# A vision block with routed experts on one core: two products of the shared expert moved ahead on VectorE, and table reads spread over three rounds on TensorE

## The chip, the cores and the metric

The kernel runs on one core of a Trainium2 chip. The metric is the time of one execution in device microseconds (us). Each engine of the core (TensorE, VectorE, ScalarE, GpSimd, SyncE) works through a list of instructions of its own, in order, and the lists meet only at semaphores. In the rows, PE is TensorE's array with its matmuls, PEld its weight loads, PEldq the sequencer that issues both, DVE is VectorE, ACT ScalarE, POOL GpSimd, and SP the engine that issues most DMAs. L957 is line 957 of the kernel before.

## The reference

Input is 64 images. A first layer embeds 196 patches of each, adds a class token and positions, and does an attention of 12 heads within the image; another class token is put in front, so that each image has 198 rows of 192 numbers. A second layer attends across the 64 images, position by position. The last layer is a mixture of experts, and that is where the change lies. For each row:

```
scores = softmax(x @ gate_w.T); the best 2 of 4 groups are kept, and in them the best 2 of 8 experts
ffn(x, W1, B1, W3, B3, W2, B2):
    h  = (x @ W1 + B1) * (x @ W3 + B3)
    xg = min(h[0::2], 7);  xl = clip(h[1::2], -7, 7)
    return (xg * sigmoid(1.702 * xg) * (xl + 1)) @ W2 + B2
out = x + ffn(x, shared weights) + sum over the chosen experts e of weight_e * ffn(x, weights of e)
```

## The kernel before, in words

All five engine programs are written out by hand: the order of the calls is the order of each engine's work. There are three stages.

**Images.** The first layer, one image after another; nothing of the change touches it.

**Groups.** The 12672 rows are cut into 99 tiles of 128, and 3 tiles are a group; there are 33 groups. A loop body called `turn(i)` stands in each engine's program; 32 turns are run, and each mixes two groups: the expert layer of group i (gate, shared expert, sending rows to the routed experts' slots) and the attention of group i+1. After the last turn, group 32's expert part is done alone. What the change concerns is the beginning of a turn:

- TensorE makes the gate's logits (L936) and then `shared_up(i)`: the first products of the shared expert for the tiles 0, 1 and 2, each 6 matmuls into bank 6, 7 and again 6 (L957). Tile 1 waits until VectorE has read the logits out of bank 7. Tile 2 reuses bank 6 and so waits for `s_hx`, the count of VectorE's products, to show that tile 0's product has been made. Then come the transposes of `heads_t(i+1)` (L833), each tile of which waits for VectorE's low parts, GpSimd's low parts and ScalarE's high parts of that tile.
- ScalarE copies half of each of the banks 6, 7, 6 to memory as it comes (`shared_up`, L1380), then makes the high parts of group i+1 (L1309), which wait for `unit_qk`, then the tanh of the shared expert (`shared_tanh`, L1385), which waits for the first limit, and then copies the transposed heads out of the banks (`heads_t`, L1315, L1320, L1324, and `heads_t_rest`, L1332), which the scores (L851) wait for.
- VectorE does, in `turn`: `gate_logits` (L1970, L1971); the last tile of `norms` (L1877); `scales`, a chain of small steps that makes reciprocal roots (L1883 to L1885, with L1675 to L1679); `unit_qk` (L1890, three tiles); `shared_product`, which for each tile waits for ScalarE's copy, multiplies it with the other half of the bank (L2028) and counts `s_hx`, and then applies the limits to all three tiles (L2033, L2034, L2036); `low_q`, the low parts (L1897, three tiles); `gate_groups` (L1976 to L1986); `shared_gated` (L2040); its share of the transposed heads (L1905); the row maxima (L1913). 
- GpSimd makes its low parts (L1569) from ScalarE's high parts.

**Experts.** 108 pairs of slot tiles, 12 to an iteration of a loop: iteration 0 stands ahead of it, 7 run in it, the last behind it. For pair q TensorE does in one round: `expert_up(q)` (12 matmuls, L1096, over the weights of the pair's experts, whose column offsets are read from a table into registers by `weights_at`, two reads to a pair, L1083), the transposes of pair q+2 and q-2 (L1077, L1106) and `expert_down(q-3)` (4 matmuls, L1115), which needs the offsets of pair q-3. Registers do not live across iterations, so the offsets of the three pairs before an iteration are read again at its head:

```
at = {}
if back:
    for r in range(-3, 0):
        at[r] = weights_at(first + r)
at[0] = weights_at(first)
```

ScalarE and VectorE turn each product into the input of the next, and GpSimd adds the result to memory by two indirect DMAs for each pair (L1626). When all have landed, SyncE copies the sum to the output.

Of the kernel before, what the change touches and what calls it, by code (L numbers as in the profile page):

```python
# [60 lines left out]
GT = 3  # L61
GROUPS = TILES // GT
# [44 lines left out]
def vit_block(nc, x, ident, base, pos, ln_w, ln_b, mean_w, keep, tri4, tri8, expand, w_map, w_qkv1, w_qkv2,  # L107
              logit, w_out, head_scale, gate_w, gate_b, w_up, w_down, b_down, h1_dram, out):
    with ExitStack() as ctx:
# [457 lines left out]
        def _(pe):  # L567
# [551 lines left out]
            def experts(i, front=True, back=True):  # L1119

                first = i * RING
                at = {}
                if back:
                    for r in range(-3, 0):
                        at[r] = weights_at(first + r)
                at[0] = weights_at(first)
                for r in range(RING):
                    q = first + r
                    expert_up(q, r, at[r], first=(not back and r < 2))
                    if r + 1 < RING:  # L1130
                        at[r + 1] = weights_at(q + 1)
                    if front or r < RING - 2:
                        turn_of = i + (1 if r < RING - 2 else 2)
                        rows_in_t(q + 2, (r + 2) % RING, turn_of * 32, first=False)
                    if back or r >= 2:
                        expert_rows_t(q - 2, (r - 2) % RING, first=(not back and r == 2))
                    if back or r >= 3:
                        expert_down(q - 3, (r - 3) % RING, at[r - 3], first=(not back and r == 3))
                return at
# [8 lines left out]
            at = experts(PAIRS // RING - 1, front=False)  # L1148
# [483 lines left out]
        def _(dve):  # L1632
# [388 lines left out]
                link(last)  # L2021
                dve.tensor_reduce(payload[:, par, :, 0:ROW + 1:ROW], slot_s[:, :, :, :], AX.X, ALU.add).then_inc(s_slot, 1)

            def shared_product(g):

                for u in range(GT):
                    dve.wait_ge(s_h1_copy, g * GT + (u + 1))
                    dve.tensor_tensor(hx_sh[:, u, :].rearrange("p (o n) -> p o n", o=2),  # L2028
                                      h1_sh[:, u, :].rearrange("p (o n) -> p o n", o=2), up_half(bank[6 + u % 2], 1),
                                      ALU.mult).then_inc(s_hx, 1)  # L2030
                dve.wait_ge(s_hx, g * GT + GT)
                gate, lin = hx_sh[:, :, 0:INNER], hx_sh[:, :, INNER:2 * INNER]
                dve.tensor_scalar(gate, gate, LIMIT, None, ALU.min).then_inc(s_xg, 1)  # L2033
                link(dve.tensor_scalar(lin, lin, 1.0, 1.0 - LIMIT, ALU.add, ALU.max))  # L2034
                dve.wait_ge(s_xg, g + 1)
                link(dve.scalar_tensor_tensor(out=lin, in0=lin, scalar=1.0 + LIMIT, in1=gate, op0=ALU.min, op1=ALU.mult))  # L2036
# [33 lines left out]
            def turn(i, par, front, landed):  # L2070
                gate_logits(i)
                norms(i + 1, (GT - 1,))
                scales(i + 1)
                unit_qk(i + 1)
                shared_product(i)
                low_q(i + 1)
                gate_groups(i)
                shared_gated(i)
                heads_t(i + 1)
                maxima(i + 1)  # L2080
                gate_experts(i)
                choose(i)
                place(i, par)
                divide(i + 1)
                if front:
                    rows(i + 2)
                down(i)
                residual(i + 1, 1 - par, landed)
                if front:
                    norms(i + 2, range(GT - 1))  # L2090
                input_low(i + 1)
# [13 lines left out]
            turn(GROUPS - 3, 0, True, 96 * ((GROUPS - 3) // 2))  # L2105
            turn(GROUPS - 2, 1, False, 96 * ((GROUPS - 1) // 2))
            gate_logits(GROUPS - 1)
            shared_product(GROUPS - 1)
            gate_groups(GROUPS - 1)
            shared_gated(GROUPS - 1)  # L2110
            gate_experts(GROUPS - 1)
# [175 lines left out]
```

## Time and profile before

| what | us |
|---|---|
| median of 3 runs | 4010.58 (4007.17 to 4012.34) |
| profiled execution, its own time | 4011.19 |
| span of its instructions | 4009.4 |
| image stage, from 0 | 1755.4 |
| group stage, 32 turns, from 1755.4 | 1729.3 |
| last group alone and the first rounds, to GpSimd's first add at 3541.7 | 57.0 |
| GpSimd's adds, first to last | 432.5 |
| output copy, from 3974.2 | 35.2 |

The stages were cut at the first instruction of the first turn on VectorE (the maxima of the logits, L1970, 1755.4) and of the last group (3484.7), and at GpSimd's first and last add. A row of the timeline is: start, duration, engine, line, operation, what is written from what is read, count of instructions merged into the row, and in brackets how long the engine had been idle before it and what released it. A row of a line's own view is: operation, count, shortest/median/longest duration in ns, first and last start in us. A row of stages is: the stretch, its length, busy time and count of PE, PEld, DVE, ACT and POOL, the mean granted clock of TensorE as a share of 2.4 GHz (0.5 is its other level, 1.2 GHz), the DMA engines' share and GB/s.

### The profile page before, as it was taken

The page shows a single profiled execution, that of the slowest core. Times are in us where ns is not written, and L with a number is a line of the kernel's source. Part 1 is how long each engine was busy: PE and PEld are TensorE (multiplying, and loading weights), DVE is VectorE, ACT ScalarE, POOL GpSimd, SP SyncE. Part 2 cuts the span into 40 slices and gives each one's busy share as a digit, 9 for nine tenths or more (in the row PEclk, how much of TensorE's full clock was granted, in tenths as well). Part 3 has the DMA queues.
Part 4 walks back from the last instruction along what each step waited for, and adds up shares of the span by engine and source line. Part 5 has one row for each costly group of instructions (what it writes and reads, how often), then busy time and mean ns, then how long its engine had stood idle before and what let it go on. Part 6 is the DMA issues. An engine that isn't in the chain of part 4 may idle for free.

```text
span 4009.4 us, 90078 instructions
## 1 busy us (share of the span) xinstructions
PE 3165.4 (79%) x28231; PEld 2631.4 (66%) x28232; DVE 2516.0 (63%) x8280; ACT 2003.4 (50%) x4990; POOL 821.1 (20%) x803
## 2 busy tenths in 40 slices
PE   6888989988999998777777777777777776678984
PEld 5677777777777777655555555555555555578884
DVE  4666666666666666556666666666666666556662
ACT  3455555555555555455444454544455545346653
POOL 1100000000000000111122122112122211257775
PEclk8999999999999999988878888888888888789997
DMA  2111111111100011010000000000000000056666
GB/s 69 42 30 30 30 30 30 30 30 30 30 29 26 29 29 30 18 34 20 20 24 24 24 24 18 18 24 24 24 24 21 21 18 24 29 101 99 99 97 145
DMA packets 138826, 150.45 MB, mean 38 GB/s; under 512 B 19634, under 2 KB 122050, under 8 KB 138473
## 3 DMA queue, kind: packets, MB, share of 16 engines
q1 hardware_dynamic: 96904, 107.12, 9.9%
q0 software_dynamic: 40608, 40.93, 6.6%
q14 instruction: 127, 1.03, 0.1%
q10 hardware_dynamic: 1152, 0.80, 0.1%
q8 instruction: 35, 0.57, 0.1%
HBM read 85.03 MB, written 73.47 MB: 40 GB/s over the span
## 4 chain that ended last, share of the span: by engine, by line
PE 53%; DVE 24%; issue 10%; ACT 10%; DVEq 1%; POOL 1%; SPq 0%; DMA 0%; POOLq 0%; ACTq 0%
PE bank L595 7%; PE bank L1096 6%; DVE row_max L1769 5%; PE bank L812 4%; PE bank L833 3%; PE bank L693 3%; PE bank L868 3%; ACT work L1343 3%; PE bank L699 2%; PE bank L621 2%; ACT work_r L1190 2%; PE bank L957 2%; PE bank L682 2%; PE bank L885 2%; PE bank L814 2%
## 5 line engine op out<-in xcount | busy, mean ns | idle before, releaser
L1208 ACT ACTIVATE work<-bank 99x396 f32<-99x396 f32 x768 | 346.9, 501 | 540.6 <-PE bank L699 539.8
L1769 DVE TENSOR_REDUCE row_max<-bank 99x2 bf16<-99x396 f32 x768 | 401.5, 564 | 112.2 <-PE bank L682 107.2
L1534 POOL TENSOR_TENSOR work_r<-work,work_r 99x384 fp32r<-99x384 f32 x128 | 110.1, 876 | 1461.1 <-ACT work_r L1190 1461.1
L1626 POOL DMA_INDIRECT acc<-work x216 | 337.5, 1562 | 125.3 <-ACT work L1477 68.1
L693 PE MATMUL bank<-work_r 128*99 128x396 f32 x768 | 318.1, 414 | 39.7 <-DVE row_max L1769 29.7
L833 PE MATMUL bank<-ident_sb,work_r 128*128 128x128 f32 x1188 | 220.8, 365 | 141.5 <-DVE work_r L1897 130.1
L682 PE MATMUL bank<-work_r 128*99 128x198 f32 x1536 | 262.7, 280 | 88.1 <-DVE row_max L1769 82.1
L833 PEld LDWEIGHTS bank<-ident_sb,work_r 128*128 128x128 f32 x1188 | 200.5, 195 | 170.2 <-issue 86.7
L1343 ACT ACTIVATE work<-bank 64x256 f32<-64x256 f32 x594 | 227.8, 383 | 149.2 <-PE bank L873 91.6
L1096 PE MATMUL bank<-w_up_hi,work_r 97*128 x864 | 266.9, 371 | 38.9 <-issue 38.3
L699 PEld LDWEIGHTS bank<-neg_ident,row_max 99*99 99x99 bf16 x3072 | 266.1, 126 | 42.6
L595 PE MATMUL bank<-work 128*99 128x192 f32 x1536 | 281.6, 334 | 1.2 <-ACT work L1166 1.2
L1569 POOL TENSOR_TENSOR work_r<-work,work_r 128x384 fp32r<-128x384 f32 x99 | 115.2, 1190 | 789.8 <-ACT work_r L1309 789.8
L682 PEld LDWEIGHTS bank<-work_r 128*99 128x99 f32 x1536 | 178.1, 166 | 145.9 <-DVE row_max L1769 143.4
L699 PE MATMUL bank<-neg_ident,row_max 99*99 99x99 bf16 x3072 | 268.6, 210 | 0.0
L595 PEld LDWEIGHTS bank<-work 128*99 128x99 f32 x1536 | 243.4, 168 | 22.0 <-issue 18.9
L957 PE MATMUL bank<-w_up_hi,work_r 97*128 97x384 f32 x396 | 144.9, 420 | 119.2 <-DVE work L2028 118.3
L812 PE MATMUL bank<-w_qkv_sb,work 97*128 97x384 f32 x396 | 195.2, 579 | 38.1 <-DVE work L1932 21.4
L1701 DVE TENSOR_TENSOR work<-bank,work 99x384 f32<-99x384 f32 x64 | 35.7, 558 | 283.5 <-PE bank L595 283.5
L1595 POOL DMA_INDIRECT slots<-work,slot_i x198 | 193.1, 975 | 76.3 <-issue 50.3
L1278 ACT ACTIVATE work<-bank 96x256 f32<-96x256 f32 x297 | 103.4, 381 | 205.6 <-PE bank L800 114.6
L1096 PEld LDWEIGHTS bank<-w_up_hi,work_r 97*128 97x128 f32 x864 | 168.8, 200 | 41.7 <-issue 41.7
(239 smaller groups left out, 7615.9 us busy)
## 6 DMA issues: line engine op xcount, KB each, us to landing
work<-in_x SPq DMA_DIRECT2D x64, 588.0 KB
work<-slots SPq DMA_DIRECT2D x216, 97.0 KB, 2.2
h_dram<-work SPq DMA_DIRECT2D x64, 148.5 KB
work<-h_dram SPq DMA_DIRECT2D x198, 48.0 KB, 2.1
acc<-work SPq DMA_DIRECT2D x198, 48.0 KB
out<-acc SPq DMA_DIRECT2D x4, 2376.0 KB, 20.8
acc<-work POOLq DMA_INDIRECT x216, 3.6
slots<-work,slot_i POOLq DMA_INDIRECT x198, 2.5
```

Of the source, the lines that this page charges most:

```text
L595: last = pe.matmul(bank[1][0:B, b * D:b * D + D], patches_t[:, c, b * B:b * B + B], w_map_sb[:, c, :], start=(b == 0 and c == 0), stop=(c ...
L682: last = pe.matmul(bank[2 + b][0:B, e * SEQ:e * SEQ + SEQ], q_bd[:, u, p, e, b * B:b * B + B], k_st[:, u, p, :], start=(e == 0), stop=True ...
L693: pe.matmul(sc[0:B, 0:2 * SEQ], k_st[:, u, p, b * B:b * B + B], q_bd[:, u, p, :, :].rearrange("p e s -> p (e s)"), start=True, stop=False, ...
L699: last = pe.matmul(sc[0:B, at:at + B], row_max[:, u, qb, 2 * p + e:2 * p + e + 1].broadcast_to([B, B]), neg_ident[0:B, 0:B], start=False, ...
L812: pe.matmul(bank[2 * u][:, 0:2 * D], x_t2[:, u, half, :], w_qkv2_sb[:, half, 0:2 * D], start=(half == 0), stop=(half == 1))
L833: last = pe.transpose(bank[2 * u + n % 2][:, at * T:at * T + T], stack2[:, u, head:head + 2, :, :].bitcast(F32).rearrange("p h c d -> p (h ...
L957: last = pe.matmul(dst, lhs[:, half, u, :], by_kind(rhs, half, EXPERTS * INNER), start=(half == 0 and n == 0), stop=(half == 1 and n == 2))
L1096: last = pe.matmul(dst, lhs[:, r % 2, b, half, :], by_kind(rhs, half, at[b]), start=(half == 0 and n == 0), stop=(half == 1 and n == 2))
L1208: act.activation(probs[:, pair_slot(u, p), b, :], bank[4 + b][0:B, 0:2 * SEQ], ACT.Exp)\
L1343: last = act.activation(probs2[own, u, :, own], bank[2 * u + min(n, 1)][own, :].rearrange("p (h s) -> p h s", h=4)[:, :, own], ACT.Exp)
L1626: pool.indirect_dma_start(acc[:, :], bass.IndirectOffsetOnAxis(ap=xs[:, r, b, ROW - 1:ROW].bitcast(U32), axis=0), y_x[:, r, b, :], None, c ...
L1769: dve.tensor_reduce(row_max[:, u, b, 2 * p:2 * p + 2], bank[2 + b][0:B, 0:2 * SEQ].rearrange("p (e s) -> p e s", e=2), AX.X, ALU.max).then ...
```

## The change

On VectorE `shared_product` is cut in two. Its multiplication takes a list of tiles, and its limits are a function of their own, `shared_limits`. In a turn, the products of tile 0 and 1 now stand behind the norms and ahead of `scales`; that of tile 2 stands where all three stood; the limits stand behind the low parts. Behind the last turn, where there is no next group, the order is as before. On TensorE the offsets of the three pairs before an iteration are no longer read at its head, but one pair in each of the rounds 0, 1 and 2, behind that round's `expert_up`. No instruction of an engine's array is added or taken away, and the number of reads is the same.

```diff
@@ experts, on TensorE
-                at = {}
-                if back:
-                    for r in range(-3, 0):
-                        at[r] = weights_at(first + r)
-                at[0] = weights_at(first)
+                at = {0: weights_at(first)}
                 for r in range(RING):
                     q = first + r
                     expert_up(q, r, at[r], first=(not back and r < 2))
+                    if back and r < 3:
+                        at[r - 3] = weights_at(q - 3)
                     if r + 1 < RING:
                         at[r + 1] = weights_at(q + 1)
@@ on VectorE
-            def shared_product(g):
-                for u in range(GT):
+            def shared_product(g, tiles):
+                for u in tiles:
                     dve.wait_ge(s_h1_copy, g * GT + (u + 1))
                     dve.tensor_tensor(hx_sh[:, u, :].rearrange("p (o n) -> p o n", o=2),
                                       h1_sh[:, u, :].rearrange("p (o n) -> p o n", o=2), up_half(bank[6 + u % 2], 1),
                                       ALU.mult).then_inc(s_hx, 1)
+
+            def shared_limits(g):
                 dve.wait_ge(s_hx, g * GT + GT)
@@ turn, on VectorE
                 gate_logits(i)
                 norms(i + 1, (GT - 1,))
+                shared_product(i, (0, 1))
                 scales(i + 1)
                 unit_qk(i + 1)
-                shared_product(i)
+                shared_product(i, (2,))
                 low_q(i + 1)
+                shared_limits(i)
                 gate_groups(i)
@@ behind the last turn
-            shared_product(GROUPS - 1)
+            shared_product(GROUPS - 1, range(GT))
+            shared_limits(GROUPS - 1)
```

In the orders below, ISA and REGISTER_ALU rows are waits and register steps. The lines of VectorE's program are two lower in the changed kernel up to L2027: its L1888 is L1890 before.

VectorE, a turn, behind the norms (work written from work and bank is a product of the shared expert; norm and rnorm belong to the scales). Before:

```order
L1877 TENSOR_REDUCE norm<-work 128x24
L1671 REGISTER_ALU
L1883 TENSOR_SCALAR norm<-norm 128x72
L1671 REGISTER_ALU
L1675 TENSOR_SCALAR rnorm<-norm 128x72
```

The change:

```order
L1875 TENSOR_REDUCE norm<-work 128x24
L1669 REGISTER_ALU
L2025 ISA
L2026 TENSOR_TENSOR work<-work,bank 128x192
L2025 REGISTER_ALU
L2026 TENSOR_TENSOR work<-work,bank 128x192
L1881 TENSOR_SCALAR norm<-norm 128x72
```

Two products, each behind a wait for ScalarE's copy, now stand between the norms and the first step of the scales.

VectorE, the same turn, behind `unit_qk` (work from rnorm is `unit_qk`; work_r is a low part; 128x3x96 are the limits). Before:

```order
L1890 TENSOR_TENSOR work<-work,rnorm 128x384 x3
L2027 ISA
L2028 TENSOR_TENSOR work<-work,bank 128x192
L2027 REGISTER_ALU
L2028 TENSOR_TENSOR work<-work,bank 128x192
L2027 REGISTER_ALU
L2028 TENSOR_TENSOR work<-work,bank 128x192
L2033 TENSOR_SCALAR work<-work 128x3x96
L2034 TENSOR_SCALAR work<-work 128x3x96
L1671 REGISTER_ALU
L2036 SCALAR_TENSOR_TENSOR work<-work 128x3x96
```

The change:

```order
L1888 TENSOR_TENSOR work<-work,rnorm 128x384 x3
L2025 REGISTER_ALU
L2026 TENSOR_TENSOR work<-work,bank 128x192
L1894 ISA
L1895 TENSOR_TENSOR work_r<-work,work_r 128x12x32
L1894 REGISTER_ALU
L1895 TENSOR_TENSOR work_r<-work,work_r 128x12x32
L1894 REGISTER_ALU
L1895 TENSOR_TENSOR work_r<-work,work_r 128x12x32
L2033 TENSOR_SCALAR work<-work 128x3x96
L2034 TENSOR_SCALAR work<-work 128x3x96
```

One product is left ahead of the low parts, and the limits have moved behind them.

TensorE, the head of an iteration of the expert loop (TENSOR_LOAD is a read of an offset). Before, eight reads stand between the branch and the first matmul; the change:

```order
L1144 COMPARE_AND_BRANCH
L1083 TENSOR_LOAD tab_w
L1083 ISA x2
L1083 TENSOR_LOAD tab_w
L1083 ISA x2
L1096 ISA
L1096 MATMUL bank<-w_up_hi,work_r 128x384
```

Two reads are left there; the other six stand in the rounds 0 to 2, which have four reads each in place of two.

## Rows read from the trace of the kernel before

**Rows 1.** Stages: the group stage, and GpSimd's adds in the expert stage.

```profile
1755.40:3484.70 1729.30, 1235.76 (x11011) 973.87 (x11012) 1133.07 (x4330) 857.02 (x2163) 326.64 (x416) 0.84 0.08 22
3541.70:3974.20 432.50, 378.98 (x2288) 369.04 (x2287) 258.17 (x726) 252.14 (x734) 337.46 (x216) 0.92 0.66 95
```

**Rows 2.** Timeline of PE, the turn that starts at 2626.24: its two long waits.

```profile
2632.06 0.69 PE L957 MATMUL bank<-w_up_hi,work_r 97*128 97x384 f32 x1 [3.33 <-DVE work L2028]
...
2638.31 1.12 PE L833 MATMUL bank<-ident_sb,work_r 128*128 128x128 f32 x4 [3.96 <-DVE work_r L1897]
```

**Rows 3.** Timeline of DVE, the same turn.

```profile
2626.24 0.18 DVE L1970 TENSOR_REDUCE g_max<-bank 128x3 f32<-128x24 f32 x1 [2.56 <-PE bank L936]
...
2627.15 0.20 DVE L1883 TENSOR_SCALAR norm<-norm 128x72 f32<-128x72 f32 x1
...
2630.24 1.50 DVE L1890 TENSOR_TENSOR work<-work,rnorm 128x384 f32<-128x384 f32 x3
2631.66 0.62 DVE L2028 TENSOR_TENSOR work<-work,bank 128x192 f32<-128x192 f32 x2
2634.75 0.36 DVE L2028 TENSOR_TENSOR work<-work,bank 128x192 f32<-128x192 f32 x1 [2.48 <-ACT work L1380]
2635.14 0.36 DVE L2033 TENSOR_SCALAR work<-work 128x288 f32<-128x288 f32 x1
...
2637.10 2.91 DVE L1897 TENSOR_TENSOR work_r<-work,work_r 128x384 fp32r<-128x384 f32 x3
...
2644.65 1.91 DVE L1905 CAST work_r<-bank 64x512 fp32r<-64x512 f32 x3 [1.50 <-PE bank L833]
```

**Rows 4.** Timeline of ACT and POOL, the same turn.

```profile
2628.77 0.33 ACT L1380 ACTIVATE work<-bank 128x192 f32<-128x192 f32 x1 [1.66 <-PE bank L957]
...
2634.62 2.64 ACT L1309 ACTIVATE work_r<-work 128x384 fp32r<-128x384 f32 x6
...
2635.64 3.48 POOL L1569 TENSOR_TENSOR work_r<-work,work_r 128x384 fp32r<-128x384 f32 x3 [23.61 <-ACT work_r L1309]
...
2637.16 0.43 ACT L1385 ACTIVATE work<-work 128x288 f32<-128x288 f32 x1
...
2639.46 0.60 ACT L1315 ACTIVATE work_r<-bank 128x512 fp32r<-128x512 f32 x1 [1.87 <-PE bank L833]
...
2643.52 0.38 ACT L1320 ACTIVATE work_r<-bank 128x256 fp32r<-128x256 f32 x1
...
2645.64 1.56 ACT L1332 ACTIVATE work_r<-bank 64x512 fp32r<-64x512 f32 x3
```

**Rows 5.** Another turn: its start on DVE, and ACT's last copies of the heads.

```profile
3220.75 0.18 DVE L1970 TENSOR_REDUCE g_max<-bank 128x3 f32<-128x24 f32 x1 [1.67 <-PE bank L936]
...
3239.19 1.55 ACT L1332 ACTIVATE work_r<-bank 64x512 fp32r<-64x512 f32 x3
```

**Rows 6.** The expert loop: PE's sequencer (eight reads at a head; the start of two rounds).

```profile
L1083 PEldq TENSOR_LOAD <-tab_w x8: 297/299/327, 3712.4 to 3717.7; - x8
...
L1088 PEldq ALU_OP  x2: 32/34/36, 3718.4 to 3721.8; - x2
```

**Rows 7.** Timeline of PE: the first matmul of iterations 1, 4 and 8.

```profile
3572.45 0.64 PE L1096 MATMUL bank<-w_up_hi,work_r 97*128 x1 [4.76 <-issue]
...
3718.77 0.68 PE L1096 MATMUL bank<-w_up_hi,work_r 97*128 x1 [4.79 <-issue]
...
3911.33 0.68 PE L1096 MATMUL bank<-w_up_hi,work_r 97*128 x1 [3.58 <-issue]
```

**Rows 8.** GpSimd's adds over the expert stage; busy, mean ns | idle before, releasers.

```profile
L1626 POOL DMA_INDIRECT acc<-work x216 | 337.5, 1562 | 125.3 <-ACT work L1477 68.1 <-issue 57.2
```

**Rows 9.** The last group alone: ACT's copy of tile 1.

```profile
3488.74 0.33 ACT L1380 ACTIVATE work<-bank 128x192 f32<-128x192 f32 x1 [1.59 <-PE bank L957]
```

**Rows 10.** Stages: from the first transposed scores to the turn's end, two turns.

```profile
2649.04:2678.62 29.58, 24.09 (x220) 17.95 (x221) 17.78 (x85) 16.47 (x42) 6.69 (x10) 1.00 0.14 41
2756.39:2790.64 34.25, 28.53 (x220) 21.45 (x221) 17.98 (x84) 16.46 (x42) 6.74 (x10) 0.85 0.12 35
```

## The prediction

> **What bounds the kernel now.** I read the stages first [rows 1]. The change touches two of them. In the group stage (1729.30 us, 32 turns, so 54.04 us a turn) no engine is busy throughout: PE has 1236 us, VectorE 1133, and TensorE's granted clock averages 0.84, so it falls to 1.2 GHz again and again. Such a stage is a chain of waits, and its price is read from one turn. In the expert stage GpSimd's adds span 432.50 us and are busy for 337.46.
>
> In the turn that starts at 2626.24, PE stands twice before its scores [rows 2]: 3.33 us ahead of the third tile of the shared expert, released by VectorE's product, and 3.96 us ahead of the heads' transposes, released by VectorE's low parts. On VectorE [rows 3] one sees why. The first two products could have run at 2629.1, when ScalarE had copied tile 1 [rows 4], but stand behind scales and `unit_qk` and run at 2631.66. So PE starts the third tile late, ScalarE copies it late, VectorE idles for 2.48 and makes the third product at 2634.75; then the limits take from 2635.14 to 2637.10, and only then come the low parts. ScalarE's high parts (2634.62) stand in the same queue behind the copy of tile 2 although `unit_qk` had given their input long before.
>
> **The group stage, step by step,** for this turn.
>
> *Added ahead of the scales.* Product 0 runs in the time in which VectorE now waits for tile 1. Product 1 waits for the copy that ends at 2628.77 + 0.33 = 2629.10, and takes 0.36 with its hand-over: the scales start at about 2629.5 instead of 2627.15 [rows 3, 4]. `unit_qk` is later by the same 2.35: its first tile is ready at 2633.15, its last at 2634.1.
>
> *The third tile.* PE goes on to it behind tile 1 without the 3.33, and ScalarE has copied it by about 2631, so product 2 waits for nothing and ends by 2634.4. The wait of 2.48 is gone.
>
> *Low parts.* They start at 2634.4 instead of 2637.10 and end at 2637.3 (2.91 long). ScalarE's high parts now wait for `unit_qk` alone: 2633.2 to 2635.8 instead of 2634.62 to 2637.26. GpSimd starts 1.02 behind them as before, so 2634.2 to 2637.7. Before, PE's transposes began 1.21 behind the start of the low parts; now that is 2635.6, which is 2.7 earlier.
>
> *What is late next.* The limits run behind the low parts, 2637.3 to 2639.2, and the first gives ScalarE its tanh at 2637.7 instead of 2637.16. In ScalarE's queue the tanh stands ahead of the copies of the transposed heads. So these cannot start when PE offers the first (about 2636.8) but at 2637.7 + 0.43 = 2638.2. Three copies of 0.60 follow, and three tiles at 1.06 (two take from 2643.52 to 2645.64): the last copies, L1332, start at 2638.2 + 1.8 + 3.2 = 2643.2 instead of 2645.64. That is 2.4 us, and it is what the turn gains; 0.3 of the 2.7 is lost in the queue behind the tanh. VectorE is no bar: the limits end 0.8 before it was free before (2640.01), and its own copies, which then waited 1.50 for PE, can start at 2644.65 - 1.50 - 0.8 = 2642.35, so the row maxima follow 2.3 to 2.4 earlier as well. Everything behind the maxima in the turn keeps its order and moves with them.
>
> *Bounds.* In the turn at 3220.75 the last copies start 18.44 after the turn's start, not 19.40 [rows 5]; if the new time is the same 16.96, that turn gains 1.5. At the other end stands the whole wait that is removed, 3.33. I take 2.4, the worked-out turn, near the middle. Over 32 turns: **77 us, with ends at 48 and 107.** The last group, done alone, keeps its order and gives nothing.
>
> **The expert stage.** At each head PE stands for 4.8 us [rows 7]. Its sequencer does the eight reads 0.757 us apart [rows 6], 6.06 in all, and no matmul is issued meanwhile. But reads are moved, not removed. A round with two reads takes the sequencer 3.4 us (3718.4 to 3721.8), hence 1.9 without. An iteration holds 12 rounds and 15 pairs of reads: 12 x 1.9 + 15 x 1.51 = 45.5 us of the sequencer, against (3911.33 - 3572.45) / 7 = 48.4 per iteration as measured. So the sequencer is nearly the bound of the whole iteration, and spreading the reads turns one gap of 4.8 into three of about 1.5. What can be gained is what the sequencer waits when it is ahead of PE; I take 46.6 an iteration, 1.1 above the sum for the branch and such waits: 1.8 x 7 = 13. The first head loses its 4.76 but for some 0.4, another 4: **17 us.** GpSimd follows, since at each head it waits for ScalarE [rows 8]. Its floor is 216 x (1.562 + 0.30) = 402 of the 432.5 us, and a wait of some 3 us for landings at the halfway point stays, so 27 is the most; the least is the first head alone, 4.
>
> The row shows the sequencer at its first read of the head at 3712.4, while PE is busy until 3718.77 - 4.79 = 3713.98: a lead of 1.6 us. The Trainium skill's page "TensorE: Matmul & The Clock Gate" gives TensorE a queue of 64 instructions in its opening table. With 44 to a round (22 matmuls and as many weight loads) and 3.4 us a round that would be a lead of some 5 us, an estimate from that page, which would hide all 4.5 us of the added reads, and by it the stage would gain 27 and the kernel come to 3907. The lead in the rows speaks against so much.
>
> **Sum.** The profiled execution took 4011.2 us, 0.6 over the median. 4011.2 - 77 - 17 = **3917 us.** Nothing else moves: no transfer is touched, and SyncE's and GpSimd's lists are the same; the image stage (1755 us) and the output copy (35 us) stay.
>
> **The rivals.**
>
> *The second copy comes late* (gain cut to half). VectorE now waits for it ahead of the scales, with everything of the next group behind it. In the last group alone, at the slow level, the copy of tile 1 ends 3488.74 + 0.33 - 3484.70 = 4.37 after the start [rows 9] instead of 2.86. With that in every turn 1.5 of the 2.4 are lost: 32 x 0.9 = 29, and with 17 the kernel takes 3965. Against it: in the turn worked out, which has PE's wait of 3.33 in it, that copy ended at 2.86.
>
> *The clock takes it back, and more* (slower). Two idle stretches of PE, 3.33 and 3.96, become one of about 5, from the end of tile 2 to the transposes. Behind the scores, a turn at full clock needs 29.58 us to its end, one at granted 0.85 needs 34.25 [rows 10]; the mean is 54.04 - (2649.04 - 2626.24) = 31.2. If every turn ended like the latter, 32 x 3.0 = 97 us come back, and with 77 and 17 gained the time is 4014, the same as now. If the low level also reaches the beginning of the turn, so that the second copy comes late as above, it is 32 x (3.0 - 0.9) - 17 = +50: **4061, slower.** The point at which it decides is the mean granted clock of the group stage: it has to fall well below 0.84. The same page of the Trainium skill, in its part 1, says that the array's clock is throttled by default and that activity releases it, which speaks against joining idle stretches. For it: the stage averages only 0.84 as it is. Against it: the sum of PE's idle time becomes smaller, and the transposes behind the wait are not what bounds ScalarE's copies.
>
> *The change does only its first half.* If the sequencer's total decides alone, the expert stage gains 4, and the time is 3930; it lies in the forecast's own range.
>
> **How the numbers follow.** The forecast, a gain of 48 to 107 in the groups and 4 to 27 among the experts, gives 3877 to 3959; chance 0.86. The late second copy, 3960 to 3990: 0.07. Clock and gain cancel, within 0.2% (8 us, about what a measurement of this kernel tells from no change): 0.03. The clock wins, slower: 0.04. The range 3877 to 3962 holds the first case and the edge of the second. Faster 0.93, same 0.03, slower 0.04.
>
> **What would show it.** Right: PE's wait ahead of the third tile is gone; one wait ahead of the transposes of about 5 us; scales start some 3.2 us into a turn, low parts some 8; ScalarE's tanh behind the first limit, and the last copies (L1332) 16.5 to 17 us into the turn; a turn of 51.6 on average at a granted clock near 0.84. In the expert loop, no gap at the head, gaps of about 1.5 in the rounds 0 to 2, 46 to 47 us an iteration. Wrong: scales later than 4.5 us into the turn, granted clock under 0.8, or an iteration still at 48.

## The result, and the profile after

The changed kernel takes **3908.22 us** (median of 4 runs, 3906.39 to 3913.90) against 4009.99 for the kernel before; the ratio is 0.9749, with a 95% interval of 0.9732 to 0.9766. The prediction was 3917, within 3877 to 3962.

The profiled execution spans 3905.8 us against 4009.4, so 103.6 went away: 88.9 in the group stage, 13.4 from its end to the kernel's end, 1.3 ahead of it. The windows of the changed kernel over its group stage and over GpSimd's adds answer to [rows 1]. The columns are the stretch, its length, then busy time and count for PE, PEld, DVE, ACT and POOL, then granted clock, DMA share and GB/s:

```profile
1754.10:3394.50 1640.40, 1197.53 (x11011) 933.28 (x11011) 1137.31 (x4330) 850.30 (x2163) 330.12 (x416) 0.88 0.08 23
3451.70:3870.60 418.90, 371.17 (x2287) 354.56 (x2285) 259.13 (x726) 251.66 (x733) 337.25 (x216) 0.96 0.68 98
```

A turn takes 1640.40 / 32 = 51.26 us instead of 54.04. The instruction counts are the same but for a record or two: nothing was removed, only moved. The granted clock of the stage rose from 0.84 to 0.88.

Here is the turn of the changed kernel that starts at 2571.90, VectorE's timeline first, beside [rows 3]. Most line numbers are lower by 2 now (L1968 was L1970, L2026 was L2028, L1895 was L1897); L2033 to L2036 are the limits in both.

```profile
2571.90 0.18 DVE L1968 TENSOR_REDUCE g_max<-bank 128x3 f32<-128x24 f32 x1 [2.38 <-PE bank L936]
...
2572.90 0.35 DVE L2026 TENSOR_TENSOR work<-work,bank 128x192 f32<-128x192 f32 x1
2574.08 0.36 DVE L2026 TENSOR_TENSOR work<-work,bank 128x192 f32<-128x192 f32 x1 [0.82 <-ACT work L1378]
2574.35 0.19 DVE L1881 TENSOR_SCALAR norm<-norm 128x72 f32<-128x72 f32 x1
...
2577.52 1.50 DVE L1888 TENSOR_TENSOR work<-work,rnorm 128x384 f32<-128x384 f32 x3
2578.93 0.35 DVE L2026 TENSOR_TENSOR work<-work,bank 128x192 f32<-128x192 f32 x1
2579.20 3.96 DVE L1895 TENSOR_TENSOR work_r<-work,work_r 128x384 fp32r<-128x384 f32 x3
2583.08 0.35 DVE L2033 TENSOR_SCALAR work<-work 128x288 f32<-128x288 f32 x1
...
2583.72 0.46 DVE L2036 SCALAR_TENSOR_TENSOR work<-work 128x288 f32<-128x288 f32 x1
```

Product 1 now waits 0.82 us for its copy, the scales (L1881) begin 2.45 into the turn, product 2 waits for nothing, and the low parts run from 7.30 to 11.26 into the turn. PE, GpSimd and ScalarE in the same turn, beside [rows 2, 4]:

```profile
2580.64 1.12 PE L833 MATMUL bank<-ident_sb,work_r 128*128 128x128 f32 x4 [5.91 <-DVE work_r L1895]
```

```profile
2579.16 3.58 POOL L1567 TENSOR_TENSOR work_r<-work,work_r 128x384 fp32r<-128x384 f32 x3 [20.45 <-ACT work_r L1307]
```

```profile
2583.46 0.45 ACT L1383 ACTIVATE work<-work 128x288 f32<-128x288 f32 x1 [2.69 <-DVE work L2033]
2583.81 1.55 ACT L1313 ACTIVATE work_r<-bank 128x512 fp32r<-128x512 f32 x3
...
2588.42 1.56 ACT L1330 ACTIVATE work_r<-bank 64x512 fp32r<-64x512 f32 x3
```

PE's wait ahead of the third tile is gone and one wait of 5.91 stands ahead of the transposes. The same holds for the whole stage: what ended the idle time of PE and its weight loads ahead of the shared expert's matmuls (L957; us, times) was, first in the kernel before and then in the changed one,

```profile
  DVE work L2028: 247.9, 64
```

```profile
  DVE g_s L1969: 4.3, 13
```

No wait for a product is left (a second entry of before, 4.7 us for the logits, is not shown). The last copies start 16.52 into the turn (19.40 before). But one row is not as foreseen. The low parts were taken at 2.91 us, as in [rows 3]; they take 3.96 here, and exactly in that stretch GpSimd makes its own low parts. At the same time the last limit, L2036, fell from 1.17 us to 0.46. The groups of the whole stage say the same, first of the kernel before, then of the changed one (behind the count: busy us, mean ns of one, idle us before):

```profile
L1897 DVE TENSOR_TENSOR work_r<-work,work_r 128x384 fp32r<-128x384 f32 x96 | 93.5, 1025 | 3.8
L2036 DVE SCALAR_TENSOR_TENSOR work<-work 128x288 f32<-128x288 f32 x32 | 37.5, 1173 | 1.1
```

```profile
L1895 DVE TENSOR_TENSOR work_r<-work,work_r 128x384 fp32r<-128x384 f32 x96 | 125.9, 1363 | 0.0
L2036 DVE SCALAR_TENSOR_TENSOR work<-work 128x288 f32<-128x288 f32 x32 | 14.7, 459 | 1.1
```

Two lengths are used below for a turn. "To the scores" is the time from the turn's first row (L1968) to PE's first scores (L851), "the rest" is from there to the next turn; both are means of the first 31 turns of a timeline. Before they are 19.85 and 34.37; after, 17.40 and 34.03. In single turns of the changed kernel the rest lies between 32.15 and 35.87 us with nearly the same instructions in it. It goes with the granted clock, as in [rows 10]: the rests at a clock of 1.00 last 32.15 to 33.30, those at 0.90 last 35.20 to 35.87.

In the expert stage, PE's first matmul of iteration 1 is at 3477.40 and that of iteration 8 at 3807.36, so an iteration is 329.96 / 7 = 47.14 us (48.41 before, [rows 7]). The first matmul of iteration 4 has no gap worth the name ahead of it now, and GpSimd's idle time has gone from 125.3 [rows 8] to 112.0 us:

```profile
3620.33 0.44 PE L1096 MATMUL bank<-w_up_hi,work_r 97*128 x1 [0.18 <-issue]
```

```profile
L1624 POOL DMA_INDIRECT acc<-work x216 | 337.9, 1564 | 112.0 <-ACT work L1475 57.5 <-issue 54.5
```

### The profile page after: what moved, and what is told of

Its sections match the earlier page's. It is cut to its first block, busy times and chain, and to the rows that moved or that the text cites. A ratio compares the mean times of both kernels' runs of the same rounds, so it can differ in the third digit from the quotient of the medians.

```text
span 3905.8 us, 90103 instructions
## 1 busy us (share of the span) xinstructions
PE 3119.0 (80%) x28231; PEld 2576.6 (66%) x28232; DVE 2522.2 (65%) x8280; ACT 1996.0 (51%) x4990; POOL 824.8 (21%) x803
## 4 chain that ended last, share of the span: by engine, by line
PE 51%; DVE 25%; issue 10%; ACT 10%; DVEq 1%; POOL 1%; SPq 0%; DMA 0%; ACTq 0%; POOLq 0%
PE bank L595 7%; PE bank L1096 6%; DVE row_max L1767 5%; PE bank L812 3%; PE bank L693 3%; ACT work L1341 3%; PE bank L868 3%; DVE work_r L1895 2%; PE bank L699 2%; PE bank L621 2%; ACT work_r L1188 2%; PE bank L957 2%; PE bank L682 2%; PE bank L1115 2%; PE bank L885 2%
## 5 line engine op out<-in xcount | busy, mean ns | idle before, releaser
L833 PE MATMUL bank<-ident_sb,work_r 128*128 128x128 f32 x1188 | 231.9, 370 | 204.1 <-DVE work_r L1895 189.8
L1624 POOL DMA_INDIRECT acc<-work x216 | 337.9, 1564 | 112.0 <-ACT work L1475 57.5
L682 PEld LDWEIGHTS bank<-work_r 128*99 128x99 f32 x1536 | 178.2, 167 | 146.0 <-DVE row_max L1767 143.5
L1096 PE MATMUL bank<-w_up_hi,work_r 97*128 x864 | 258.0, 360 | 1.8 <-issue 1.2
L868 PE MATMUL bank<-work_r 128*128 128x256 f32 x594 | 148.1, 331 | 56.5 <-DVE row_max L1911 35.5
L693 PEld LDWEIGHTS bank<-work_r 128*99 128x99 f32 x768 | 128.9, 168 | 77.2 <-DVE row_max L1767 76.2
```

The source lines that it names most:

```text
L682: last = pe.matmul(bank[2 + b][0:B, e * SEQ:e * SEQ + SEQ], q_bd[:, u, p, e, b * B:b * B + B], k_st[:, u, p, :], start=(e == 0), stop=True ...
L693: pe.matmul(sc[0:B, 0:2 * SEQ], k_st[:, u, p, b * B:b * B + B], q_bd[:, u, p, :, :].rearrange("p e s -> p (e s)"), start=True, stop=False, ...
L833: last = pe.transpose(bank[2 * u + n % 2][:, at * T:at * T + T], stack2[:, u, head:head + 2, :, :].bitcast(F32).rearrange("p h c d -> p (h ...
L868: pe.matmul(dst[:, m * 2 * T:(m + 1) * 2 * T], k_st2[:, u, p, :], q_bd2[:, u, p, :, :].rearrange("p e s -> p (e s)"), start=(m == 0), stop ...
L1096: last = pe.matmul(dst, lhs[:, r % 2, b, half, :], by_kind(rhs, half, at[b]), start=(half == 0 and n == 0), stop=(half == 1 and n == 2))
L1624: pool.indirect_dma_start(acc[:, :], bass.IndirectOffsetOnAxis(ap=xs[:, r, b, ROW - 1:ROW].bitcast(U32), axis=0), y_x[:, r, b, :], None, c ...
```

## The experiments

The diffs are cut to the calls that matter.

### The two halves apart

e1 puts the table reads of before into the changed kernel; e2 puts the new reads into the kernel before.

```diff
 e1:  def experts(...):       as in the kernel before
 e2:  VectorE's turn(...)     as in the kernel before
```

> The VectorE part of the change alone; the expert loop reads its weight offsets as before. Theory (the two halves are separate): the group stage is the changed kernel's, about 1640 us against 1729, the expert iteration stays at 48.4 us with the idle 4.8 us at each head, and the time is 4010 - 89 = 3921 us. Rival (the shorter expert stage came from the higher granted clock that the new group stage leaves behind, not from the reads): the iteration is 47.1 us here too and the time is the changed kernel's, 3908 us.

> The reads alone; VectorE's order as before. Theory: group stage unchanged at 1729 us, expert iteration 47.1 us instead of 48.4, first head 4.8 us shorter, time 4010 - 13 = 3997 us. Rival (the clock did it): iteration 48.4 us, at most the first head's 4 us gained, 4006 us.

Measured: e1 3916.38 us, ratio 0.9762 (0.9743 to 0.9781); e2 4001.08 us, ratio 0.9963 (0.9950 to 0.9977). The gains of 2.4% and 0.4% add up, within their intervals, to the 2.5% of the whole. GpSimd's adds last from the first start to the last end 432.5 us before, 428.9 in e1, 419.1 in e2, 419.6 after. So the reads alone bring the whole 13 us of the expert stage (the iteration is 47.95 in e1 and 47.08 in e2). The VectorE half alone brings some 4 there, but nothing beside the new reads (419.1 without it, 419.6 with it). The rival, by which the new group stage did it, is refuted as the cause in the changed kernel.

### The two moves of VectorE apart

e3 keeps products 0 and 1 ahead of the scales but puts the limits back ahead of the low parts. e4 keeps the limits behind but makes all three products behind `unit_qk`.

```diff
 e3:                              e4:
-    low_q(i + 1)                 -    shared_product(i, (0, 1))
     shared_limits(i)                  scales(i + 1)
+    low_q(i + 1)                      unit_qk(i + 1)
                                  -    shared_product(i, (2,))
                                  +    shared_product(i, range(GT))
```

> The changed kernel with the limits put back ahead of the low parts; products 0 and 1 stay ahead of the scales. Theory (both moves are needed, each brings about half): the third product ends 7.3 us into the turn, the limits take 1.9 to 2.0, the low parts start at 9.3 instead of 10.9 (before) or 7.3 (changed kernel), the last copies follow at 18.1 into the turn instead of 19.4 or 16.5; 32 x 1.3 = 42 and 13 for the reads: 3955 us. Rival A (the removed wait for the third tile carries it all): 3908 us. Rival B (the limits carry it all, the earlier products only delay the scales): 3997 us.

> The changed kernel with all three products behind unit_qk as before, and the limits behind the low parts. Theory: PE's wait of 3.3 us ahead of the third tile is back, the third product ends 8.9 us into the turn, the low parts start there instead of at 10.9, the last copies at 17.9; 32 x 1.5 = 48 and 13 for the reads: 3949 us. Rival A (the removed wait carries it all): 3997 us. Rival B (the limits carry it all): 3908 us.

Measured: e3 3995.87 us, ratio 0.9936 (0.9913 to 0.9959); e4 3972.34 us, ratio 0.9882 (0.9847 to 0.9917). Neither theory nor rival. The runs scatter widely (e3 from 3977.66 to 3998.75, e4 from 3950.66 to 3987.31), and the intervals leave some 9 and 14 us either way. By the ratios, of 4015.24 us, e3 takes 26 off and e4 47, of which the reads have 15 (e2). So the earlier products alone bring about 11, the limits alone about 32, and both together, in e1, 96. The moves are worth far more together than one by one.

A turn shows where. To the scores: e3 19.06, e4 18.84, e1 17.41, so the gains are 0.79 and 1.01 apart and 2.44 together. The rest: e3 35.26, e4 34.77, e1 33.74. What e3 gains ahead of the scores is lost again behind them, and part of what e4 gains. This larger part goes with the granted clock of the rest: 0.91 in e3, 0.93 in e4 and before, 0.97 in e1 (the table at the end of the experiments has it kernel by kernel). Why the clock of the rest differs so between these orders is not shown.

The smaller part, 0.64 a turn, is seen on VectorE. One turn of e3, VectorE's rows and then GpSimd's:

```profile
2629.32 0.35 DVE L2026 TENSOR_TENSOR work<-work,bank 128x192 f32<-128x192 f32 x1
2629.71 1.06 DVE L2033 TENSOR_SCALAR work<-work 128x288 f32<-128x288 f32 x1
2630.69 1.06 DVE L2034 TENSOR_SCALAR work<-work 128x288 f32<-128x288 f32 x1
2631.79 1.05 DVE L2036 SCALAR_TENSOR_TENSOR work<-work 128x288 f32<-128x288 f32 x1
2632.97 1.50 DVE L1895 TENSOR_TENSOR work_r<-work,work_r 128x384 fp32r<-128x384 f32 x3
```

```profile
2629.55 2.98 POOL L1567 TENSOR_TENSOR work_r<-work,work_r 128x384 fp32r<-128x384 f32 x3 [23.20 <-ACT work_r L1307]
```

Now it is the limits that run beside GpSimd's low parts, and each takes 1.06 us, one for each of GpSimd's three; behind them, with GpSimd done, three low parts take 1.50 us altogether. The same limits take 0.34 to 0.46 where GpSimd is idle. So the earlier products bring the limits forward into GpSimd's stretch and lose there 2 us of what they win (3.13 us from the first limit's start to the last one's end, 1.10 in the changed kernel). The 1.9 to 2.0 expected for the limits came from [rows 3], where only the last of them met GpSimd.

The Trainium skill's page "SBUF — State Buffer", section "SBUF: two separate sides", says that VectorE and GpSimd share one pair of ports, that whichever starts first holds it for its whole instruction while the other waits, and that this concerns VectorE's operations in a mode that uses both of its ports, or with two inputs in SBUF beside a GpSimd operation that reads SBUF. These rows agree: a limit of 0.35 us lasts as long as a GpSimd operation (1.02 us in this kernel). Which of the two cases each limit is, they do not show.

### Low parts without GpSimd

e5 lets VectorE make GpSimd's low parts of the keys too, tile by tile.

```diff
 VectorE, low_q:      for u in range(GT):
+                         dve.wait_ge(s_hi2, ...)
+                         dve.tensor_tensor(stack2[:, u, H:2 * H, 1:4:2, :], ...).then_inc(s_lo2_k, 1)
                          dve.wait_ge(s_hi2, ...)
 GpSimd:          for g in range(GROUPS):
-                     if g + 1 < GROUPS: low_k(g + 1)
                      count(g)
```

> The changed kernel, but VectorE makes GpSimd's low parts of the keys too, in the same loop (key, query, tile by tile); GpSimd does none in the turns. Theory (VectorE and GpSimd hold each other up while both work on the same kind of operands; a low part alone takes 0.57 us, as where the limits stand ahead of them): six low parts take 3.4 us instead of three in 3.96, nothing of VectorE is stretched, the last copies come 0.5 us earlier, 32 x 0.5 = 16: 3892 us. Rival (the 1.36 us is what a low part costs at that place, with or without GpSimd): six take 8.2 us, 32 x 4.2 = 134 us more: 4042 us.

Measured: 3891.85 us, ratio 0.9698 (0.9683 to 0.9713). The groups of its VectorE over the group stage (keys, queries):

```profile
L1894 DVE TENSOR_TENSOR work_r<-work,work_r 128x384 fp32r<-128x384 f32 x96 | 52.8, 550 | 0.0
L1898 DVE TENSOR_TENSOR work_r<-work,work_r 128x384 fp32r<-128x384 f32 x96 | 52.7, 549 | 0.0
```

A low part at the same place takes 0.55 us instead of 1.36. Six in a row take 2.90 us (2577.38 to 2580.28 in one turn), less than three did beside GpSimd. That the stretching comes from GpSimd is shown, and the rival falls. The total hit its expectation by luck, through two errors: the scores come 1.10 earlier (16.30), not 0.5, and the rest of the turn is 34.56 instead of 34.03.

### The tanh behind the first copies

```diff
 ScalarE, turn:
-    shared_tanh(i)
     heads_t(i + 1)          (the first three copies)
+    shared_tanh(i)
     heads_t_more(i + 1)     (the second loop of heads_t)
```

> The changed kernel with ScalarE's tanh behind the first three copies of the transposed heads, where the prediction had the tanh hold them. Theory on record (the tanh in ScalarE's queue is what is late next): the first copy starts 1.9 us earlier, at 10.0 into the turn, and the last copies 1.0 to 1.9 earlier, 32 to 60 us: 3848 to 3876 us. Rival (the third tile's low part, and PE's transposes behind it, hold the third copy): the third copy cannot start before 12.4 into the turn, against 13.0 now, so the last copies gain at most 0.3 and the time is 3898 to 3908 us.

Measured: 3907.61 us, ratio 0.9737 (0.9721 to 0.9753); the changed kernel has 0.9749. ScalarE in the turn of e6 that starts at 2578.90:

```profile
2588.79 0.60 ACT L1313 ACTIVATE work_r<-bank 128x512 fp32r<-128x512 f32 x1 [1.02 <-PE bank L833]
2590.08 0.60 ACT L1313 ACTIVATE work_r<-bank 128x512 fp32r<-128x512 f32 x1 [0.69 <-PE bank L833]
2591.38 0.60 ACT L1313 ACTIVATE work_r<-bank 128x512 fp32r<-128x512 f32 x1 [0.70 <-PE bank L833]
...
2595.41 1.56 ACT L1332 ACTIVATE work_r<-bank 64x512 fp32r<-64x512 f32 x3
```

The first copy starts 9.89 into the turn instead of 11.91, and then each copy waits for PE, 1.30 us apart, the pace of the low parts. The last copies start 16.51 into the turn instead of 16.52. The tanh held nothing that mattered: the low parts' pace did.

### Keys first

e7 joins e5 and e6, makes the keys' low parts ahead of the queries', lets PE's first transposes wait for the keys alone, and puts VectorE's choice of groups behind the maxima.

```diff
 PE, heads_t:     if n == 0: ...
-                     pe.wait_ge(s_lo2_q, g * GT + (u + 1))
                      pe.wait_ge(s_lo2_k, g * GT + (u + 1))
+                 if n == 1:
+                     pe.wait_ge(s_lo2_q, g * GT + (u + 1))
 VectorE, turn:   low_q(i + 1)          (keys of three tiles, then queries)
                  shared_limits(i)
-                 gate_groups(i)
                  shared_gated(i)
                  heads_t(i + 1)
                  maxima(i + 1)
+                 gate_groups(i)
```

> e5 and e6 together, with VectorE making the three low parts of the keys first, PE's first transposes (keys only) waiting for those alone, and VectorE's choice of expert groups behind the row maxima. Theory (the low parts, stretched by GpSimd's, set when the scores start): PE's third transposes start 1.3 us earlier than in the changed kernel, the last copies at 15.3 into the turn instead of 16.5, the scores 1.2 earlier; 32 x 1.2 = 38: 3870 us. Rival (the time is given back behind the scores, as in the runs with one half of the VectorE move, where the rest of a turn took 34.8 to 35.3 us instead of 34.0): 3900 to 3910 us.

Measured: 3888.27 us, ratio 0.9689 (0.9675 to 0.9704), with single runs from 3869.11 to 3892.64. The profile is of the lowest of these. In it the scores come 15.66 into a turn, 1.74 earlier than in the changed kernel, and the rest is 34.70, 0.67 longer. Theory and rival are both true: the chain got shorter by more than expected, and in most runs more than half of that (31 x 1.74 = 54 us) is given back behind it.

### One read for a pair

```diff
-    return [pe.value_load(tab_w[0:1, bass.ds(q * 2 + b, 1)], min_val=0, max_val=...) for b in range(2)]
+    return nc.values_load_multi_w_load_instructions(tab_w[0:1, bass.ds(q * 2, 2)],
+        engines=[PE], min_val=0, max_val=..., skip_runtime_bounds_check_because=...)[1]
```

> The changed kernel; a pair's two weight offsets come by one read into two registers, without the bounds assertion that the program runs behind each read now. Theory (reads on PE's sequencer set the iteration until GpSimd's adds do): the rounds with four reads take 3.5 us instead of 4.9 to 5.3, and the iteration falls from 47.1 us to GpSimd's floor of 24 x 1.864 = 44.7, 7 x 2.4 = 17 and 2 at the first head: 3890 us. Rival (GpSimd's adds, with their waits for landings, bound the stage already): iteration 47 us, 3908 us.

Measured: 3893.16 us, ratio 0.9696 (0.9683 to 0.9709). PE's sequencer on the reading line, the changed kernel and then e8 (ns minimum, median, maximum):

```profile
L1083 PEldq FUSED_REGOPS  x467: 46/151/165, 3435.1 to 3845.7; - x156
L1083 PEldq TENSOR_LOAD <-tab_w x264: 293/302/540, 3434.5 to 3845.3; - x132
L1083 PEldq SEQ_ASSERT  x264: 18/18/32, 3435.3 to 3846.0; - x132
```

```profile
L1083 PEldq TENSOR_LOAD <-tab_w x132: 529/549/822, 3440.5 to 3828.5; - x132
```

A pair is now 0.55 us on the sequencer; two reads with their bounds were 1.51 [rows 6]. e8 both joins the reads and leaves the bounds check out; what each brings was not tried apart. GpSimd's row in e8:

```profile
L1625 POOL DMA_INDIRECT acc<-work x216 | 338.1, 1565 | 98.7 <-issue 59.5 <-ACT work L1476 39.3
```

The adds last 407.1 us, and the only gap over half a microsecond among the 216 is the 3.66 at the halfway point. An iteration of PE is 43.91 on average; GpSimd's 24 adds of it, with 0.31 between them, take 24 x (1.565 + 0.31) = 45.0, so GpSimd is the bound. The theory holds: the reads with their checks were still worth 12.5 us of GpSimd's stretch after the change, and GpSimd, not PE, is what stops it there.

### Both, and the clock

e9 is e7 and e8 in one. e10 is the changed kernel with transposes of the identity on PE, which nobody reads, in two of its waits. e11 has only the first of the two. e12 is e9 with 36 and 8 of them.

```diff
 PE, turn:        shared_up(i)
+                 pe.wait_ge(s_hx, i * GT + 2)
+                 fill(7, 16)          # e10, e11: 16; e12: 36 transposes of the identity into bank 7
                  heads_t(i + 1)
                  ...
                  project(i + 1)
+                 fill(0, 6)           # e10: 6; e11: none; e12: 8
                  rows_t(i + 2)
```

> e7 and e8 in one kernel. Theory (they lie in different stages and add): group stage as in e7, GpSimd's adds in 407 us as in e8, 3888 - 15 = 3873 us. Rival (the expert loop, once free of its reads, is held by something that e7's group stage leaves behind): not below 3885 us.

> The changed kernel with harmless transposes of the identity on PE, whose results nobody reads: 16 in the wait ahead of the heads' transposes (5.6 us long) and 6 in the wait ahead of the next group's rows (1.5 us). Theory (the low granted clock behind these waits comes from PE standing idle in them, so that joining idle stretches has its price, as the rival on record has it): the granted clock of the group stage rises above 0.88, the rest of a turn behind the first scores falls from 34.0 us towards the 32.2 of its best turns, up to 32 x 1.8 = 58 us: 3850 to 3890 us. Rival (the low stretches do not depend on these two waits): granted clock 0.88 or lower, 3905 to 3925 us.

> e10 with the 16 transposes ahead of the heads' transposes alone, without the 6 ahead of the next rows. Theory (the stretch of 5.6 us that the change makes by joining two waits is what lowers the clock): most of e10's 37 us stays, 3871 to 3885 us, rest of a turn at most 33.4 us. Rival (the waits behind the scores do it, the joined wait has no price): rest of a turn 34.0 us, 3900 to 3910 us.

> e9 with PE's harmless transposes, 36 ahead of the heads' transposes (0.11 us each as e10 shows, in a wait of 5.0 us) and 8 ahead of the next rows (in a wait of 1.3 us). Theory (the shorter chain of e9 is given back behind the scores because of the clock): scores 15.6 us into a turn as in e9, the rest 32.3 to 33.0 us instead of 35.3, a turn of 48.2 us; 3880 - 31 x 2.7 = 3796 us, 3790 to 3825 us. Rival (the rest of e9's turn is longer for another reason, the choice of groups put behind the maxima): rest 35 us, 3870 to 3885 us.

Measured: e9 3879.98 us, ratio 0.9673 (0.9657 to 0.9689); e10 3871.11 us, 0.9654 (0.9637 to 0.9672); e11 3912.91 us, 0.9748 (0.9731 to 0.9765); e12 **3857.74 us**, 0.9614 (0.9600 to 0.9628), the fastest of all. The windows of one stretch of the group stage in the changed kernel, e10, e11, e9 and e12, where the count shows how far each has come and the figure behind the five engines is the granted clock:

```profile
1754.10:3340.00 1585.90, 1159.90 (x10662) 903.23 (x10662) 1103.55 (x4212) 823.24 (x2095) 319.81 (x403) 0.88 0.08 24
```

```profile
1754.10:3340.00 1585.90, 1223.21 (x11595) 976.81 (x11594) 1126.36 (x4288) 844.70 (x2147) 323.36 (x406) 0.93 0.08 24
```

```profile
1754.10:3340.00 1585.90, 1210.88 (x11003) 957.76 (x11002) 1090.59 (x4139) 814.06 (x2070) 313.34 (x393) 0.89 0.08 23
```

```profile
1754.10:3340.00 1585.90, 1206.23 (x10727) 956.07 (x10726) 1084.13 (x4314) 838.75 (x2114) 208.06 (x310) 0.87 0.08 24
```

```profile
1754.10:3340.00 1585.90, 1294.83 (x12266) 1046.65 (x12266) 1095.54 (x4378) 848.93 (x2143) 207.99 (x310) 0.94 0.08 24
```

In e10 the granted clock is 0.93, the scores come at 17.36 as without the fill, and the rest of a turn falls from 34.03 to 32.92: the 37 us are the clock's, since work was only added. In e11 the clock is 0.89, the rest 34.68 (its profile is of the longest of its runs, 3926.59 us), and the median time that of the changed kernel. So filling the long joined wait alone brings nothing, and with six more transposes, 0.82 us of PE in a wait behind the scores, some 40 us are gained. e10's theory holds and e11's falls: activity in the wait that the change joins gives back nothing by itself. Whether the six alone would do it was not tried.

e9 reaches its sum but for 7 us: the adds last 405.6, as in e8, and the rest of a turn is 35.32. e12 brings the clock to 0.94, but only 22 of the 84 us that I expected: the rest is still 34.81, and no turn of it is below 33.60. The two parts of a turn tell why (means of the first 31 turns, in us, with the granted clock of that part alone):

| kernel | to the scores | its clock | the rest | its clock |
|---|---|---|---|---|
| before | 19.85 | 0.68 | 34.37 | 0.93 |
| changed | 17.40 | 0.73 | 34.03 | 0.96 |
| e1 | 17.41 | 0.73 | 33.74 | 0.97 |
| e3 | 19.06 | 0.73 | 35.26 | 0.91 |
| e4 | 18.84 | 0.68 | 34.77 | 0.93 |
| e5 | 16.30 | 0.78 | 34.56 | 0.93 |
| e7 | 15.66 | 0.78 | 34.70 | 0.93 |
| e9 | 15.68 | 0.78 | 35.32 | 0.91 |
| e10 | 17.36 | 0.81 | 32.92 | 0.99 |
| e11 | 17.36 | 0.82 | 34.68 | 0.93 |
| e12 | 15.53 | 1.00 | 34.81 | 0.91 |

Two stretches, to the scores and the rest, of a turn of e10 and of a turn of e12:

```profile
2357.23:2374.41 17.18, 11.79 (x68) 10.26 (x66) 14.95 (x48) 9.26 (x25) 3.58 (x3) 0.80 0.00 1
2374.41:2406.90 32.49, 26.45 (x298) 20.02 (x299) 20.67 (x90) 17.39 (x44) 6.68 (x10) 1.00 0.13 37
```

```profile
2358.89:2374.18 15.29, 11.45 (x88) 10.13 (x86) 12.25 (x34) 9.60 (x25) 0.00 (x0) 1.00 0.00 1
2374.18:2408.66 34.48, 29.45 (x300) 22.75 (x301) 22.43 (x105) 17.37 (x44) 6.67 (x10) 0.90 0.12 35
```

The mean clock of the stage hides where the low level falls. e12's 36 transposes keep the clock up ahead of the scores, where it is worth almost nothing (15.53 at 1.00 against 15.68 at 0.78 in e9: there the turn waits for VectorE), and the low level stands in the rest, as in e9. In e10 it is the other way round. So the low level does not cost more in e12; it stands where PE is busy for most of the time (29.45 of 34.48 us in the turn shown). The choice of groups behind the maxima is not the cause either: e9 has it too, and a rest of it at full clock lasts 32.17, against 32.15 for the shortest of the changed kernel:

```profile
1874.02:1906.19 32.17, 25.79 (x292) 19.33 (x293) 22.48 (x105) 17.36 (x44) 6.72 (x10) 1.00 0.13 37
```

What sets the clock of the rest stays open.

## Why the prediction was right

**The turn's chain.** To the scores the turn lost 2.45 us where 2.4 was forecast, and the rows named as signs came: no wait ahead of the third tile, 5.91 ahead of the transposes, the tanh 11.56 into the turn (forecast 11.46), the last copies at 16.52 (forecast 16.96). Two of its terms were mis-sized with opposite signs. *Added ahead of the scales* took 3.26 to the scales; it was 2.45, because in this turn the copy of tile 1 ends 2.14 into the turn and not 2.86. Both turns are extremes: over 31 turns that copy ends 2.14 to 2.89 into the turn in the kernel before (mean 2.49) and 2.14 to 2.76 in the changed one (mean 2.43), and there the scales start at 2.74 on average. *Low parts* were kept at 2.91 and took 3.96, because they moved wholly into GpSimd's stretch. The scales' 0.81 and the low parts' 1.05 nearly cancel, and that is luck (on average the last copies start 16.76 into the turn). The 2.91 from the trace of before was itself a mixture, between 1.50 for three without GpSimd (e3) and 3.96 wholly beside it.

**What is late next.** The step "the tanh stands ahead of the copies" was wrong as a cause. The numbers fitted, since the copies behind the first three (L1318) start 13.34 into the turn with the tanh ahead of the three, and 13.33 in e6 with it behind them. What is late next is the pace of the low parts: e5 made them faster, and the scores came 1.10 us earlier.

**The group stage.** 88.9 instead of 77: 32 x 2.45 = 78 is the chain, and 32 x 0.34 = 11 the rest of the turn, shorter at a granted clock of 0.96 in it instead of 0.93. The prediction held the clock of the stage near 0.84, and it was 0.88.

**The expert stage.** 13.4 instead of 17. The gap at the head went into three, as foreseen (first matmuls 5.8, 4.7 and 5.2 us apart in the three rounds of iteration 4 that read two pairs, 3.4 in the next), but an iteration is 47.14, not 46.6, and in seven of them 8.9 us were gained, not 13; the first head brought 4.8 (30.8 us from GpSimd's first add to the first matmul of iteration 1 before, 26.0 after). e8 shows that the term was right in kind: with fewer, unchecked reads the iteration falls further until GpSimd stops it. The Trainium skill's page "TensorE: Matmul & The Clock Gate" gives TensorE a queue of 64 instructions in its opening table. The estimate from it, by which the reads would be hidden and the stage gain 27, is not borne out: most of the rest came only when the reads themselves were cut (407.1 us for the adds in e8).

**The rivals.** *The second copy comes late*: it ends 2.14 to 2.76 into the turn, so no. *The clock takes it back, and more*: it did not happen here (the clock of the rest rose from 0.93 to 0.96), but in other orders time is lost to the clock. In e3, e4, e5, e7 and e9 the rest of a turn is 0.5 to 1.3 us longer than after, at a clock of 0.91 to 0.93, and eats a good part of what was gained ahead of it. Its place is another, as far as e11 shows: filling the joined wait alone gains nothing. Part 1 of the same page of the Trainium skill says that activity of the array releases its clock; e10 agrees (0.93 against 0.88 in the stage), but e11 and e12 show that what this is worth depends on where in the turn the clock rises. *Only the first half* of the expert change: e2 refutes it.

## What to carry to other kernels

Before moving an operation on VectorE, look at what GpSimd does in the stretch that it lands in: the same operation took 0.55 or 1.36 us, and 0.35 or 1.06, by that alone, and a duration read in its old place is no estimate for the new one. In a stage where TensorE's granted clock goes up and down, count a shorter chain and the clock behind it separately, and read the clock in the part of the turn where PE is busy most, not as the mean of the stage: two moves that brought 11 and 32 us alone brought 96 together. A register read with its bounds costs PE's sequencer 0.75 us that no engine's busy time shows.

## What was not expected of the hardware

- VectorE beside GpSimd: three limits of 0.34 to 0.46 us take 1.06 each, low parts of 0.55 take 1.36; GpSimd's own operation rises from 1.02 to 1.22 us beside low parts.
- A granted clock of 1.00 instead of 0.78 ahead of the scores was worth 0.15 us a turn (e12, e9); 0.99 instead of 0.96 behind them was worth 1.1 (e10, the changed kernel).
- Work that nobody needs made the kernel faster: 22 transposes a turn, 2.7 us of PE (1.91 and 0.82), took 37 us off, and the 16 alone nothing.
- The table read: 0.30 us for one value and 0.55 for two in one read, beside 0.15 for a register operation of its bounds.
